# One lift's two passes taken apart in a graph network's search loop, and the second one placed elsewhere

### Which function is being tuned?

```python
# x: 2048 x 256, adj: 2048 x 2048, all float32
h = relu(layernorm(x)); x = x + gat(h, adj)          # attention layer, elu
X = relu(layernorm(x)); S = adj + eye
Rf = S / S.sum(axis=1, keepdims=True); Rb = S / S.sum(axis=0)[:, None]
Xf, Xb, Xa, Z = X, X, X, 0
for s in range(2):                                   # the two steps
    logits = (Xa @ W1) @ W2 @ (Xa @ W3).T
    # nucleus: of each row keep the largest entries that hold 0.9 of its softmax
    A = softmax(where(in_nucleus(logits, 0.9), logits, -inf))
    Xf, Xb, Xa = Rf @ Xf, Rb @ Xb, A @ Xa
    Z = Z + Xf @ U1[s] + Xb @ U2[s] + Xa @ U3[s]
out = x + layernorm(X + Z) * gamma + beta
```

### What was edited?

In step one the last lift of a pair's second tile is split into two tasks, its Relu pass (`relu_lift`) and its Sign pass (`sign_lift`). One table entry changes: lifts are now put ahead of the copies of the first mix's use (`use_mix`) and no longer ahead of those of the second (`odd_use_mix`). In pairs 3 to 7 ScalarE's order around the last lift goes from

```diff
-LIFTS_BEFORE = ({"spread": 1, "mix": 1, "odd_mix": 1, "turn_mix": 1, "odd_use_mix": 1}, {"mix": 1, "odd_mix": 2, "second": 3})
+LIFTS_BEFORE = ({"spread": 1, "mix": 1, "odd_mix": 1, "turn_mix": 1, "use_mix": 1}, {"mix": 1, "odd_mix": 2, "second": 3})
...
         if kind == "logits" and t % 2 and t > 1:
             q = t // 2
             for k in range(LIFTS[step][q]):
-                lifts += [("lift", t - 1, k), ("lift", t, k)] * (k > 0) + [("steer", q, k)]
+                if k and step == 0:
+                    lifts += [("lift", t - 1, k), ("relu_lift", t, k), ("sign_lift", t, k)]
+                elif k:
+                    lifts += [("lift", t - 1, k), ("lift", t, k)]
+                lifts.append(("steer", q, k))
...
-                    if kind in ("lift_from", "lift", "steer"):
+                    if kind in ("lift_from", "lift", "relu_lift", "sign_lift", "steer"):
...
-                        if kind == "lift":
-
-                            e = E[:, t % SLOTS, :]
+                        e = E[:, t % SLOTS, :]
+                        if kind in ("lift", "relu_lift"):
+
                             act.wait_ge(act_done, max(moved, done.n - 1))
                             done.on(nc.scalar.activation(lifted[:, 0, :], e, ACT.Relu, bias=nth[:, t:t + 1],
                                                          accum_out=above[:, t:t + 1]))
+                        if kind in ("lift", "sign_lift"):
+
                             act.wait_ge(act_done, max(moved, done.n - 1))
                             done.on(nc.scalar.activation(lifted[:, 1, :], e, ACT.Sign, bias=nth[:, t:t + 1],
                                                          accum_out=signs[:, t:t + 1]))
```

### What does the profiler show before the change?

The page is one execution under the profiler, slowest core; times in us unless marked ns, Lnnn a source line. Parts: engine busy times, 40 slices in busy tenths (PEclk is TensorE's granted clock), DMA queues, the critical chain, the costliest instruction groups (busy, mean ns, idle before and its releaser), DMA issues.

```text
span 1047.6 us, 12795 instructions
## 1 busy us (share of the span) xinstructions
PE 969.1 (93%) x3847; PEld 647.1 (62%) x3847; DVE 891.6 (85%) x2800; ACT 665.8 (64%) x1447; POOL 148.8 (14%) x139
## 2 busy tenths in 40 slices
PE   4899999898899999898989999889989997999997
PEld 3777786587667665575756654346455655646566
DVE  4799997498988999998989107999999999999997
ACT  4555796373677887787862325837695777768302
POOL 0000000111011203123032000320210221020311
PEclk9799999999999999999999999999998999999999
DMA  9503320334102011010100003211110020111102
GB/s 297 198 5 157 161 81 0 121 124 158 41 3 79 1 41 41 1 41 1 41 4 38 1 1 125 81 40 41 41 41 21 21 81 0 41 41 41 40 1 81
DMA packets 14872, 62.14 MB, mean 59 GB/s; under 512 B 2000, under 2 KB 8400, under 8 KB 8400
## 3 DMA queue, kind: packets, MB, share of 16 engines
q1 hardware_dynamic: 14800, 61.30, 16.0%
HBM read 57.10 MB, written 4.19 MB: 59 GB/s over the span
## 4 chain that ended last, share of the span: by engine, by line
DVE 42%; PE 39%; ACT 12%; issue 5%; DMA 1%; DVEq 0%; POOL 0%; SPq 0%; ACTq 0%; POOLq 0%
PE banks L990 23%; DVE mbuf L1360 8%; PE banks L1106 6%; DVE arena L1446 6%; DVE mbuf L1440 4%; DVE nmax L1332 4%; DVE arena L1558 3%; DVE arena L1230 3%; PE banks L980 3%; ACT lifted L756 2%; DVE arena L1234 2%; PE banks L1025 2%; ACT arena L581 2%; PE banks L1011 2%; DVE junk L1367 2%
## 5 line engine op out<-in xcount | busy, mean ns | idle before, releaser
L990 PE MATMUL banks<-arena 128*128 128x256 f32 (+1 forms) x1024 | 351.2, 493 | 5.0 <-issue 2.6
L990 PEld LDWEIGHTS banks<-arena 128*128 128x128 f32 x1024 | 189.8, 192 | 121.5 <-issue 106.7
L990 PE MATMUL banks<-Xn,arena 128*128 128x257 f32 (+1 forms) x1024 | 239.3, 382 | 0.7 <-ACT arena L581 0.7
L990 PEld LDWEIGHTS banks<-Xn,arena 128*128 128x128 f32 x1024 | 188.3, 191 | 35.1 <-issue 10.9
L581 ACT ACTIVATE arena<-banks 128x512 f32<-128x512 f32 (+3 forms) x206 | 103.6, 524 | 132.3 <-PE banks L1011 82.3
L566 POOL TENSOR_TENSOR Xb<-Xb,arena 128x256 f32<-128x256 f32 x94 | 108.5, 1154 | 549.4 <-ACT arena L581 459.0
L1360 DVE SCALAR_TENSOR_TENSOR mbuf<-arena,th 128x2048 uint8<-128x2048 f32 x56 | 134.1, 2432 | 0.9
L1332 DVE TENSOR_REDUCE nmax<-banks 128x1 f32<-128x2048 f32 x32 | 72.9, 2278 | 67.5 <-PE banks L1025 67.5
L1042 PE MATMUL banks<-arena 128*128 128x257 f32 x512 | 117.0, 389 | 7.6 <-DVE arena L1234 7.6
L1446 DVE MAX8 arena<-mbuf 128x8 f32<-128x64 f32 (+1 forms) x768 | 120.7, 233 | 2.2
L1042 PEld LDWEIGHTS banks<-arena 128*128 128x128 f32 x512 | 98.1, 194 | 26.2 <-DVE arena L1234 11.5
(11 more groups left out here) (181 smaller groups left out, 1035.3 us busy)
## 6 DMA issues: line engine op xcount, KB each, us to landing
arena<-in_adj SPq DMA_DIRECT2D x48, 1024.0 KB, 4.8
Xb<-in_x SPq DMA_DIRECT2D x4, 512.0 KB, 7.3
x_scratch<-Xb SPq DMA_DIRECT2D x1, 2048.0 KB, 6.9
Xn<-x_scratch SPq DMA_DIRECT2D x1, 2048.0 KB, 10.8
out<-Xb SPq DMA_DIRECT2D x2, 896.0 KB, 4.2
U12s<-in_L_gnn_U SPq DMA_DIRECT2D x4, 256.0 KB, 9.2
U3s<-in_L_gnn_U SPq DMA_DIRECT2D x2, 256.0 KB, 8.8
arena<-in_L_gnn_W SPq DMA_DIRECT2D x1, 256.0 KB, 4.8
```

Source lines behind the costliest of these rows:

```text
L990: last = nc.tensor.matmul(pr[:, n % 2, 0:width], panel[:, j * P:(j + 1) * P], right[:, j, 0:width], start=j == 0, stop=j == NT - 1)
```

### What were the times without the change?

| | |
|---|---|
| median of 3 runs | 1050.02 us |
| the profiled execution, its span | 1049.4 us, 1047.6 us |
| mean granted TensorE clock | 0.976 |
| busy: TensorE, VectorE, ScalarE, GpSimd | 93%, 85%, 64%, 14% |
| chain that ended last: VectorE, TensorE, ScalarE, issue | 42%, 39%, 12%, 5% |
| 56 Relu passes (L753), mean of one | 1996 ns |
| 56 Sign passes (L756), mean of one | 1989 ns |
| one steer of ScalarE (308.65 to 311.17 us) | 2.52 us |
| VectorE's begin (L1354), pairs 1 to 7 of step one | 265.68, 313.34, 360.47, 405.38, 450.20, 494.99, 539.56 us |

### What happened to the run time?

New time over old: 0.9964, so close to no change.

The changed kernel takes 1046.83 us, the median of 7 runs (1045.41 to 1048.26), against 1050.02 us for the kernel before in 7 runs (1049.44 to 1052.39). The ratio is 0.9964, 95% interval 0.9949 to 0.9979: faster, by 3.2 us by the medians and 3.8 us by the ratio. The median lies 0.3 us above the range that was given; by the ratio, 1050.02 us would come down to 1046.2, which lies inside it. The kernel before also has longer executions: of the 59 more that were timed beside the experiments, 31 took 1048.0 to 1050.9 us and 28 took 1052.7 to 1056.3, so that there a ratio can say more than the difference of two medians. The profiled execution after took 1046.83 us, its span is 1044.9 us (1047.6 before), its mean granted clock 0.98 (0.976 before).

What follows compares the result with a forecast made beforehand. VectorE's search was taken to pace step one's steady pairs, held back by TensorE's late first use and the steer. With 6.8 us of VectorE's waits gone and TensorE about 7.5 us sooner at the end, it forecast 1042.5 us, range 1040.0 to 1046.5.

Steps and rivals of the forecast that it cites:

- TensorE reaches the first use 2 us sooner and does it 1.7 us faster.: Step one, first mix's use: TensorE comes some 3.5 us sooner, 2 us of wait and 1.7 of slow matmuls.
- VectorE's waits for the steer (6.8 us in all) vanish in pairs 4 to 7.: Heads of four pairs' searches in step one: VectorE's waits of 1.34, 1.35, 1.31 and 2.80 us go, 6.8 together.
- Pair two waits 3.0 us more, and nearly all is absorbed.: Pair two: later steer adds 3.0 us of wait, nearly all absorbed in VectorE's 2.86 us idle before its maximum.
- TensorE enters the last stretch of step one (the flips of tiles 12 and 13) 7.5 us sooner.: End of step one: TensorE leads and enters about 7.5 us sooner, held then by VectorE's last kept rows but one.
- Step two is merely shifted.: Step two, behind step one: it only starts sooner and is otherwise unchanged, after a lead of about 7.5 us.
- The strongest way to the other side, 1053 us: Step one: Sign pass delays the uses' copies, TensorE's waits stay, VectorE waits 0.5 to 1 us longer each pair; slower 0.05.

### Why was the prediction right in its direction and too large in its size?

**The main cause of the measured gain is TensorE's clock: it no longer falls to half behind TensorE's wait in front of the first mix's use (its product with U3).** Before, in the four pairs of step one whose lifts are those of pairs 4 to 7, TensorE stood idle for 2.8 us there, because ScalarE ran the Sign pass ahead of the copy that TensorE needed. The granted clock then fell to half (0.50 or 0.51 in the 3.4 us behind the wait): in the pair around 484 us four matmuls took 3.61 us instead of 1.9. The second use, the steer and VectorE's next search came that much late. The moved Sign pass leaves 0.87 us of idle time, and in pairs 4 to 7 the granted clock stays at 1.00.

In the steady pairs the clock alone is enough for the gain. With TensorE's wait filled by idle matmuls in the old order, the Sign pass and the copy where they were, the clock stayed full in pairs 4 to 6, the three periods between VectorE's begins of pairs 3 and 6 shrank by 3.5 us, where the change shrinks them by 2.9, and the kernel took 1047.36 us, ratio 0.9960, where the change has 0.9964. In a trace of the kernel before with GpSimd's additions made small, two equal waits of 2.33 us were followed once by the full clock and a period of 42.68 us, once by the half clock and one of 44.37. The Trainium skill, in "TensorE: Matmul & The Clock Gate", Part 1, says that the throttled clock is the default state and that activity releases it; the traces agree, as a wait filled with matmuls of no use kept the clock at 1.00.

In the last pair the shorter wait counts as well. Of its 3.4 us, 2.0 are wait (2.85 us down to 0.87) and 1.5 the four matmuls (3.41 us down to 1.95); that split is a sum of two rows, and no run separates the two. Nor is it shown that the clock is needed for the gain in the steady pairs: the sooner copy may do as well by itself. In one pair with the Sign pass moved and the steer left in place the clock fell all the same (at 520.6 us), four matmuls took 2.83 us, and VectorE still waited for no steer.

Point by point:

- *TensorE reaches the first use 2 us sooner and does it 1.7 us faster.* Right in the pair around 484 us: its wait went from 2.78 to 0.87 us, the four matmuls from 3.61 to 1.96 us. In the other three the matmuls took 2.95, 3.39 and 3.41 us before, so that they gave 1.0 to 1.5 us.
- *VectorE's waits for the steer (6.8 us in all) vanish in pairs 4 to 7.* Right, all four. That the three before the last are worth 4.0 us was too much: the periods from pair 3 to pair 6 shrank by 2.9 us. VectorE's own work grew by 0.5 us a pair, because GpSimd's additions, now at another time, ran beside more of its passes: two short passes took 0.69 and 0.94 us instead of 0.48. With the additions made small in both kernels the same three periods shrank by 4.1 us. The Trainium skill's "GPSIMD Engine Reference", section Specifications, says that GpSimd shares its SBUF interfaces with VectorE and contends with instructions of two SBUF inputs; the lengthened passes here are of that kind.
- *Pair two waits 3.0 us more, and nearly all is absorbed.* Right: 2.70 us of wait, and VectorE's row maximum behind it, for which it used to wait 2.86 us for TensorE, 0.14 us later. The begin of pair 3 then came 0.62 us later (361.09 against 360.47 us).
- *TensorE enters the last stretch of step one (the flips of tiles 12 and 13) 7.5 us sooner.* Mis-sized: 5.6 us, counted from the begin of pair 1. The last pair gave 3.4 us, near the 3.5 forecast; what is missing is mainly the 1.1 us of the three periods and 0.7 us lost by the begin of pair 3.
- *Step two is merely shifted.* This is the step that failed. From the last stretch of step one to the end the profiled execution took 509.2 us instead of 506.2. The granted clock fell for longer in two places where it had fallen before. Before, then after, at the passage to step two:

```profile
621.10:624.50 3.40, 3.40 (x5) 1.35 (x4) 0.00 (x0) 0.00 (x0) 0.00 (x0) 0.50 0.00 0
624.50:627.90 3.40, 3.40 (x12) 1.28 (x12) 0.00 (x0) 0.00 (x0) 0.00 (x0) 1.00 0.00 0
```

```profile
613.50:616.90 3.40, 3.40 (x11) 2.37 (x11) 0.00 (x0) 1.84 (x4) 0.00 (x0) 0.50 0.00 0
616.90:620.30 3.40, 3.40 (x5) 1.33 (x5) 0.00 (x0) 0.00 (x0) 0.00 (x0) 0.50 0.00 0
```

  VectorE's row maximum in front of this place came 5.7 us sooner than before (610.72 against 616.41 us), the next one 4.0 (624.92 against 628.94). So this place took 1.7 us of the lead. The second place is at 880 us: the clock stood at half for 3.4 us there before and for 6.8 us after, and the lead of VectorE's maxima fell from 4.0 us (917.55 against 921.56 us) to 3.0 (945.22 against 948.18). In all eight other traces of this study the clock stood at half there for 6.8 us; the profile of the kernel before is the exception. This part of the kernel, whose code differs in none of the nine traces but for the size of GpSimd's additions in two, took between 505.7 and 509.2 us in them. So this loss is put down to where in its course the clock falls in one execution, not to the change; that is argued from the equal code, and that it costs every execution 3 us isn't shown.
- *The strongest way to the other side, 1053 us*, in which the Sign pass holds the copies back in its new place and the later steer makes VectorE wait longer: it did not come. But the later steer, which the change has too, showed no gain of its own: with the Sign pass moved and the steer left in its old place the kernel took 1043.88 us, ratio 0.9932 (0.9908 to 0.9956), VectorE waited for no steer, and the periods from pair 3 to pair 6 were 43.4 us instead of 43.9. The rest of that trace's lead over the changed kernel lies in code that both share. The steer alone moved gave 1049.07 us, ratio 0.9979 (0.9957 to 1.0).

So the forecast had the direction, the places and the last pair's size. It failed in carrying 7.5 us from one stage to the end of the kernel undiminished, and it left GpSimd's additions beside VectorE's passes out when it turned waits into time.

### What carries over to other kernels?

A wait of TensorE costs more than itself when the granted clock falls behind it: read the matmuls behind the wait and price them at both clocks. To learn which share is the clock's, fill the wait with matmuls of no use that end before what is awaited; here 2.3 us of them brought the kernel to ratio 0.9960, where the reordering has 0.9964, and 4.9 us of them gave nothing (0.9988, 0.9965 to 1.0012). When a wait of VectorE is taken away, look at what GpSimd does beside it at the new time, and don't carry a gain of one stage to the end without some allowance for the clock behind it.

### What did the runs show of the hardware?

- After the same wait of 2.8 us in front of the first use the clock fell for about 3.4 us, for twice that, or not at all: with the steer alone moved, one trace had periods of 44.28 us with the full clock, 45.97 us with one such stretch and 47.28 us with a doubled one. Behind waits of 0.87 us in this place it stayed full in every pair of the changed kernel's trace. A kernel that kept the long waits in all pairs but the last spread by 11 us over ten runs (1041.32 to 1052.16), the kernel before by 8 over 59, the one with filled waits by 5 over ten; the changed kernel spread by 2.9 over seven, but in the seven beside it so did the kernel before, so that a narrower spread isn't shown for the change.
- One fp32 matmul of the code counts as two in the trace: 11 of them are x22, 4.91 us, and 5 are x10, 2.32 us.
- Two VectorE passes over 128x256 with two operands took 0.69 and 0.94 us while a pair of GpSimd additions of 128x256 ran (480.81 us, 1.60 us), 0.48 us otherwise; passes over 128x2048 went from 2.35 to as much as 2.81 us.
